# Top-64 attention: lower masks by an add, the 64th score picked for two tiles at a time, later requests for the next head's scores

**Trace summary.** One profiled execution on the slowest core, in us unless ns is written; L12 is line 12 of the kernel. 1 busy time (PEld: TensorE's weight loads), 2 busy tenths in 40 slices (PEclk: granted clock), 3 DMA queues, 4 the chain that ended last, 5 costly groups with the idle time before them and its releaser, 6 DMA issues.

```text
span 1744.2 us, 22328 instructions
## 1 busy us (share of the span) xinstructions
PE 1336.2 (77%) x5296; PEld 574.6 (33%) x5296; DVE 1129.9 (65%) x5369; ACT 845.9 (48%) x1540; POOL 672.6 (39%) x343
## 2 busy tenths in 40 slices
PE   6794378777777877787778777787863679999987
PEld 2451022222222222222222223222221345555664
DVE  4536877776786677767676676677527755553645
ACT  5324356454655555555455545545421247776241
POOL 0300766565655555655565556555610100000000
PEclk9796578877887788778777787888776889999978
DMA  7014000000000000000000000000000031110001
GB/s 277 0 52 144 1 10 13 15 10 10 14 14 10 9 18 10 9 9 18 10 9 9 17 12 9 10 19 1 1 11 9 1 98 45 44 44 18 1 1 49
DMA packets 34513, 46.25 MB, mean 27 GB/s; under 512 B 5187, under 2 KB 27253, under 8 KB 33653
## 3 DMA queue, kind: packets, MB, share of 16 engines
q1 hardware_dynamic: 34420, 45.32, 7.9%
HBM read 36.39 MB, written 8.91 MB: 26 GB/s over the span
## 4 chain that ended last, share of the span: by engine, by line
PE 46%; DVE 32%; ACT 9%; issue 8%; POOL 2%; DMA 1%; SPq 1%; ACTq 0%; DVEq 0%; POOLq 0%; another core or an unknown queue 0%
PE wide L571 5%; DVE work L1454 5%; DVE work L1512 5%; PE wide L495 4%; PE wide L614 4%; DVE work L1511 4%; PE wide L612 4%; PE bank L801 4%; PE wide L590 4%; PE wide L611 3%; PE bank L634 3%; PE wide L488 3%; DVE work L1469 3%; ACT work L1028 3%; PE wide L791 2%
## 5 line engine op out<-in xcount | busy, mean ns | idle before, releaser
L1267 POOL TENSOR_SCALAR work<-work 128x1024 uint8<-128x1024 f32 x128 | 474.4, 3706 | 202.5 <-DVE work L1472 186.0
L1454 DVE MAX8 work<-work 128x8 f32<-128x64 f32 x2048 | 315.8, 218 | 8.3 <-ACT work L1028 8.3
L571 PE MATMUL wide<-work,w_conv2T 128*128 128x512 bf16 x512 | 204.4, 503 | 92.7 <-ACT work L1028 62.7
L1035 ACT ACTIVATE sq<-work 128x1024 bf16<-128x1024 f32 x128 | 146.1, 1141 | 236.6 <-DVE work L1527 236.6
L1467 DVE TENSOR_SCALAR work<-below,work 128x9 f32<-128x9 f32 x128 | 36.0, 281 | 259.7 <-PE wide L590 140.1
L590 PE MATMUL wide<-w_qkvT,halved 128*128 128x512 bf16 x256 | 114.6, 543 | 115.7 <-POOL w_qkvT L1258 115.7
L1258 POOL TENSOR_SCALAR w_qkvT<-work 128x1024 uint8<-128x1024 f32 x128 | 143.4, 1121 | 73.6 <-DVE work L1527 64.7
L1469 DVE MAX8 work<-wide 128x8 f32<-128x1024 f32 x128 | 156.6, 1223 | 0.0
L1028 ACT ACTIVATE work<-wide 128x1024 f32<-128x1024 f32 x128 | 131.1, 1024 | 50.8 <-POOL work L1267 28.5
L1044 ACT ACTIVATE w_qkvT<-work 128x1024 bf16<-128x1024 f32 x128 | 146.8, 1147 | 0.0
L1052 ACT ACTIVATE xin<-wide 128x512 f32<-128x512 f32 x128 | 76.0, 594 | 136.9 <-PE wide L614 136.9
(11 more groups left out here) (293 smaller groups left out, 2026.7 us busy)
## 6 DMA issues: line engine op xcount, KB each, us to landing
work<-bk_dram SPq DMA_DIRECT2D x64, 96.0 KB
bk_dram<-work SPq DMA_DIRECT2D x8, 384.0 KB, 5.7
w_conv2T<-bq_dram SPq DMA_DIRECT2D x64, 48.0 KB
work<-dq_dram SPq DMA_DIRECT2D x64, 48.0 KB
work<-dk_dram SPq DMA_DIRECT2D x64, 48.0 KB
vB<-in_ctxV SPq DMA_DIRECT2D x1, 2176.0 KB, 8.8
ctxT<-in_ctxT SPq DMA_DIRECT2D x1, 2048.0 KB, 17.8
work<-bk_dram SPq DMA_DIRECT2D x32, 64.0 KB
```

Of the source, the lines that this page charges most:

```text
L571: return nc.tensor.matmul(dst[:, 512 * hh:512 * hh + 512], b_q[:, j, k * P:(k + 1) * P], b_k[:, j, 512 * hh:512 * hh + 512], start=True, s ...
L1267: nc.gpsimd.tensor_scalar(unsel_top[:, j % 2 * 4 + k, :], b_x[:, j % 2 * 4 + k, :], b_ext[:, j % 2, k, 10:11], -STEEP, ALU.subtract, ALU.m ...
L1454: return nc.vector.max(b_cand[:, j % 2, :, blk * TB + k], runs[:, :, blk, :])
```

**Timings so far.**

| what | before |
|---|---|
| median of 3 runs | 1743.4 us (1741.25 to 1747.95) |
| profiled execution | 1746.0 us, span 1744.2 us, granted TensorE clock 0.813 |
| TensorE matmuls busy | 1336.2 us (77%) |
| VectorE busy | 1129.9 us (65%) |
| ScalarE busy | 845.9 us (48%) |
| GpSimd busy | 672.6 us (39%) |

**Task.**

```python
def cross_attention(query, key, value, Wq, Wk):
    q = split_heads(einsum('bsd,ed->bse', query, Wq))
    k = split_heads(einsum('bsd,ed->bse', key, Wk))
    v = split_heads(value)
    scores = einsum('bhqa,bhka->bhqk', q, k) * DH ** -0.5
    soft = softmax(scores)
    vals, idx = top_k(soft, 64)
    hard = zeros_like(soft).at[..., idx].set(vals)
    w = hard / (hard.sum(-1, keepdims=True) + 1e-9)
    return einsum('bhqv,bhva->bhqa', w, v)

x = x + linear_attention_and_mlp_0(layernorm(x))
x = x + cross_attention(layernorm(x), ctx, ctx, Wq, Wk)
x = x + ffn_0(layernorm(x))
x = x + attention_1(layernorm(x))
x = x + cross_attention_1(layernorm(x), ctx, ctx)
x = x + experts_1(layernorm(x))
```

**Change tried.** The lower mask adds instead of subtracting, and the picked score is stored negated for it. The pick is split: the next 8 scores are taken tile by tile (`b_next8`), and the rest, with other instructions, for two tiles at once (`b_least`). TensorE's `b_below` waits for `b_next8`. TensorE asks for the next head's scores after the turns of k = 1 and 3 and then twice among the attend products, ScalarE copies them from k = 2 on and copies the row of head j-3 at k = 0. GpSimd copies the values after the first two upper masks. Semaphores of the splits are shared by two stages.

```diff
@@ sync
-                sp.wait_ge(sem("b_part3"), g + 1)
+                sp.wait_ge(sem("part3"), g + 1)
...
@@ tensor
             def b_below(i, j, k):
 
-                wait(pe, "b_least", i * 16 + (4 * j + k))
+                wait(pe, "b_next8", i * 16 + (4 * j + k))
...
-                    if more and k >= 1:
-                        b_scores(*nxt, k - 1)
+                    if more and k % 2:
+                        b_scores(*nxt, k // 2)
                 if one:
                     b_shifts(*one)
-                if more:
-                    b_scores(*nxt, 3)
-                if two:
-                    for kt in range(CTB):
-                        b_attend(*two, kt)
+                for k in range(2, TB):
+                    if more:
+                        b_scores(*nxt, k)
+                    if two:
+                        for kt in range(4 * k - 8, 4 * k - 4):
+                            b_attend(*two, kt)
@@ scalar
                     if two:
                         b_weights(*two, 2 * k)
+                    if three and k == 0:
+                        b_out_row(*three)
                     if one and k >= 1:
                         b_total(*one, k - 1)
                     if two:
                         b_weights(*two, 2 * k + 1)
-                    if more and k >= 1:
-                        b_copy(*nxt, k - 1)
-                    if three and k == 1:
-                        b_out_row(*three)
+                    if more and k >= 2:
+                        b_copy(*nxt, k - 2)
                 if one:
                     b_total(*one, 3)
                     b_shift_row(*one)
                 if more:
+                    b_copy(*nxt, 2)
                     b_copy(*nxt, 3)
@@ gpsimd
                 nc.gpsimd.tensor_scalar(unsel_top[:, j % 2 * 4 + k, :], b_x[:, j % 2 * 4 + k, :], b_ext[:, j % 2, k, 10:11],
-                                        -STEEP, ALU.subtract, ALU.mult).then_inc(sem("b_unsel"), 1)
+                                        -STEEP, ALU.add, ALU.mult).then_inc(sem("b_unsel"), 1)
...
             for head in range(HEADS):
-                b_values(head)
                 b_above_of(head, 0)
                 b_above_of(head, 1)
+                b_values(head)
@@ vector
-            def b_least(i, j, k):
-
-                h, n = j % 2, 4 * j + k
-                dve.wait_ge(sem("b_below"), i * 16 + (n + 1))
-                dve.wait_ge(sem("b_signs"), i * 16 + (n + 1))
-                skip = stepped(nc.vector.tensor_scalar(b_skip[:, k % 2, :], below[:], b_ext[:, h, k, 9:10], MARK,
-                                                       ALU.is_gt, ALU.mult))
-                next8 = stepped(nc.vector.max(b_ext[:, h, k, 1:9], wide[1][:]))
+            def b_next8(i, j, k):
+
+                dve.wait_ge(sem("b_below"), i * 16 + (4 * j + k + 1))
+                gate(1)
+                nc.vector.max(b_ext[:, j % 2, k, 1:9], wide[1][:]).then_inc(sem("b_next8"), 1)
+
+            def b_least(i, j, u):
+
+                n, ext = 4 * j + 2 * u, b_ext[:, j % 2, 2 * u:2 * u + 2]
+                dve.wait_ge(sem("b_signs"), i * 16 + (n + 2))
+                skip = stepped(nc.vector.tensor_tensor(b_skip[:, u], below[:].unsqueeze(1).broadcast_to([P, 2, 9]),
+                                                       ext[:, :, 9:10].broadcast_to([P, 2, 9]), ALU.is_gt))
                 after(skip)
-                after(next8)
-                nc.vector.tensor_tensor_reduce(out=b_pick[:, k % 2, :], in0=b_skip[:, k % 2, :], in1=b_ext[:, h, k, 0:9],
-                                               scale=1.0, scalar=MARK, op0=ALU.add, op1=ALU.max,
-                                               accum_out=b_ext[:, h, k, 10:11]).then_inc(sem("b_least"), 1)
+                dve.wait_ge(sem("b_next8"), i * 16 + (n + 2))
+                after(stepped(nc.vector.scalar_tensor_tensor(out=b_pick[:, u], in0=b_skip[:, u], scalar=-MARK,
+                                                             in1=ext[:, :, 0:9], op0=ALU.mult, op1=ALU.subtract)))
+                nc.vector.tensor_reduce(ext[:, :, 10], b_pick[:, u], AX.X, ALU.min).then_inc(sem("b_least"), 2)
...
                     if one and k >= 1:
-                        b_least(*one, k - 1)
+                        b_next8(*one, k - 1)
+                    if one and k == 2:
+                        b_least(*one, 0)
+                if one:
+                    b_next8(*one, 3)
                 if three:
                     b_output(*three)
                 if one:
-                    b_least(*one, 3)
+                    b_least(*one, 1)
...
-            link(nc.vector.tensor_tensor(same, log[:, :, 0:9], log[:, :, 10:11].broadcast_to([P, HEADS * TB, 9]), ALU.is_equal))
+            link(nc.vector.tensor_tensor(same, log[:, :, 0:9], log[:, :, 10:11].broadcast_to([P, HEADS * TB, 9]), ALU.add))
+            link(nc.vector.tensor_scalar(same, same, 0.0, None, ALU.is_equal))
```

More of the change, by code:

```diff
@@ L220, in decoder @@
         b_oT = w["projT"][:].rearrange("p a d -> p (a d)")
-        b_skip = b.take(2, 9)
-        b_pick = b.take(2, 9)
+        b_skip = b.take(2, 2, 9)
+        b_pick = b.take(2, 2, 9)
         b_all = b.take(4, TB)
@@ L439, in _ @@
                 dst = (dq_dram, dk_dram)[m % 2][:, chunk * P:(chunk + 1) * P, :]
-                sp.wait_ge(sem("d_part3"), m + 1)
+                sp.wait_ge(sem("part3"), len(B_UNITS) + m + 1)
                 sp.dma_start(dst.rearrange("a r s -> r a s"), d_part[:, m % 4]).then_inc(sem(f"stored{m % 4}"), 16)
@@ L1013, in b_split1 @@
                 nc.scalar.activation(b_part[:, g % 4, 0, :], half(g // 2 % 2, g % 2), ACT.Copy,
-                                     scale=DH ** -0.5 if B_UNITS[g][0] else 1.0).then_inc(sem("b_part1"), 1)
+                                     scale=DH ** -0.5 if B_UNITS[g][0] else 1.0).then_inc(sem("part1"), 1)
             b_split1(0)
@@ L1020, in _ @@
                 act.wait_ge(sem("b_rest"), g + 1)
-                nc.scalar.activation(b_part[:, g % 4, 1, :], b_rest[:, g % 2, :], ACT.Copy).then_inc(sem("b_part2"), 1)
+                nc.scalar.activation(b_part[:, g % 4, 1, :], b_rest[:, g % 2, :], ACT.Copy).then_inc(sem("part2"), 1)
             def b_copy(i, j, k):
@@ L1140, in _ @@
                         act.wait_ge(sem(f"stored{m % 4}"), B_STORED + 16 * (m // 4))
-                    nc.scalar.activation(d_part[:, m % 4, 0, :], d_val[:, m % 2, :], ACT.Copy).then_inc(sem("d_part1"), 1)
+                    nc.scalar.activation(d_part[:, m % 4, 0, :], d_val[:, m % 2, :], ACT.Copy).then_inc(sem("part1"), 1)
                 if m >= 1:
                     act.wait_ge(sem("d_rest"), m)
-                    nc.scalar.activation(d_part[:, (m - 1) % 4, 1, :], d_rest[:, (m - 1) % 2, :], ACT.Copy).then_inc(sem("d_part2"), 1)
+                    nc.scalar.activation(d_part[:, (m - 1) % 4, 1, :], d_rest[:, (m - 1) % 2, :], ACT.Copy).then_inc(sem("part2"), 1)
             for n in range(4):
@@ L1424, in b_split3 @@
             def b_split3(g):
-                dve.wait_ge(sem("b_part2"), g + 1)
+                dve.wait_ge(sem("part2"), g + 1)
                 nc.vector.tensor_tensor(b_part[:, g % 4, 2, :], b_rest[:, g % 2, :], b_part[:, g % 4, 1, :],
-                                        ALU.subtract).then_inc(sem("b_part3"), 1)
+                                        ALU.subtract).then_inc(sem("part3"), 1)
             for g in range(len(B_UNITS)):
@@ L1432, in _ @@
                     b_split3(g - 2)
-                    dve.wait_ge(sem("b_part3"), g - 1)
-                dve.wait_ge(sem("b_part1"), g + 1)
+                    dve.wait_ge(sem("part3"), g - 1)
+                dve.wait_ge(sem("part1"), g + 1)
                 nc.vector.scalar_tensor_tensor(out=b_rest[:, g % 2, :], in0=half(g // 2 % 2, g % 2),
@@ L1756, in _ @@
                 if 1 <= m <= C * B * 2:
-                    dve.wait_ge(sem("d_part1"), m)
+                    dve.wait_ge(sem("part1"), len(B_UNITS) + m)
                     if m >= 3:
-                        dve.wait_ge(sem("d_part3"), m - 2)
+                        dve.wait_ge(sem("part3"), len(B_UNITS) + m - 2)
                     nc.vector.tensor_tensor(d_rest[:, (m - 1) % 2, :], d_val[:, (m - 1) % 2, :], d_part[:, (m - 1) % 4, 0, :],
@@ L1762, in _ @@
                 if m >= 2:
-                    dve.wait_ge(sem("d_part2"), m - 1)
+                    dve.wait_ge(sem("part2"), len(B_UNITS) + m - 1)
                     nc.vector.tensor_tensor(d_part[:, (m - 2) % 4, 2, :], d_rest[:, m % 2, :], d_part[:, (m - 2) % 4, 1, :],
-                                            ALU.subtract).then_inc(sem("d_part3"), 1)
+                                            ALU.subtract).then_inc(sem("part3"), 1)
             v4 = d_v.rearrange("p (b h q e) -> p b h q e", b=B, h=H, q=TB)
```

**After the run.** Change in run time: -5.7%.

The kernel after takes 1643.8 us (median of 4 runs, 1642.1 to 1647.0), the kernel before 1743.5 us beside it. The ratio is 0.9428, 95% interval 0.9404 to 0.9451, about 100 us less.

What follows compares the result with a forecast made beforehand. No engine was taken as full; each head's loop of waits between engines bounds the stage. Savings of 3.5 us x 32 = 112 us, less 4 us kept back, give 1743 - 108 = 1635 us, range 1580 to 1690.

Steps and rivals of the forecast that it cites:

- the row copy: TensorE's idle before the turn back, waiting for ScalarE's row copy: an earlier copy removes most of 2.2 us a head, 1.8 us.
- the last sign: The last pick's 3.30 us wait for the last sign: moved scores and an earlier maximum save 1.5 us a head.
- the pick's short instructions: VectorE's short pick instructions, now two sets for four tiles, save about 0.2 us a head.
- the add: GpSimd's lower mask falls from 3.71 to 1.12 us, 331 us less, little on the path; mostly pays for picking in pairs.
- 4 kept back: Of the 112 us gain, 4 us withheld for attend products that now carry two score pairs.
- another way to lose: Third upper mask late for TensorE, denser attend phase delays next head's first mask: 1 us a head beyond gains, 1775 us; slower 0.06.

**Why the forecast of the time held and its terms did not.**

The forecast was 1635 us (1580 to 1690) and faster; 1643.8 us was measured. The direction, the size and the first cause were right; the other terms came out otherwise. In us, the forecast was 58 for the row copy, 48 for the last sign, 6 for the pick's short instructions, nothing for the add, less 4 kept back; the runs gave 94, 0, -13 and 18. That the totals, 108 and 99, lie so close is luck: the errors offset one another.

**The main cause is one wait of TensorE: the turn back of an older head waited for ScalarE's row copy, which stood behind a copy of scores in ScalarE's order.** With the row copy moved alone, from the end of k = 1 to k = 0, the kernel took 1648.4 us against 1742.3 us, 94 us where the whole change gave 100 us. (The forecast had the copy come up to three ScalarE instructions earlier; it is six: a sign, a total, three exponentials and the copy of scores.)

- **The row copy, forecast at 1.8 us a head, 58 us: right cause, too small.** It measured 94 us, 2.9 us a head. The forecast counted the idle time only: 17.8 us in eight heads, 2.2 us each (68.4 us over all 32), and took most of that. It left out what TensorE does behind the gap. In the head looked at, the matmuls of the scores ahead of the gap ran at 2.4 GHz (0.59 us for two), the gap was 2.37 us, and the turn back and the next mask's products behind it ran at 1.2 GHz (1.89 us instead of 1.06 us, 1.04 instead of 0.60, 1.06 instead of 0.59). With the row copy moved the granted clock of that phase was 0.90 instead of 0.77, and over all heads the median matmul of the turn back took 258 ns instead of 370 ns. Over the whole span the same 5,296 matmuls were busy 1283.1 us instead of 1336.2 us: 53 us of the 98 us by which the profiled spans differ are faster matmuls, 45 us are less idle time. The Trainium skill, in "TensorE: Matmul & The Clock Gate", Part 1, says that a clock gate passes half or all of TensorE's clock by how busy it has lately been; the trace agrees in that the matmuls behind the gap took up to twice as long. Less idle time did not bring the clock back in every run: with the scores and their copies moved alone TensorE idled 63 us less, its matmuls were busy 1342.4 us, and the gain was 42 us.
- **The last sign, forecast at 1.5 us a head, 48 us, for scores moved and the maximum taken ahead of the sign: this step failed.** With the whole order of work moved (row copy, later scores and copies, values after two masks) the kernel took 1648.1 us, with the row copy alone 1648.4 us: the later scores and copies add nothing to it. VectorE's waits for signs were 115.8 us before, 99.5 us with the row copy alone and 104.6 us with the whole order. The split pick, which takes the maximum ahead of the sign, brought them to 9.0 us, but VectorE's waits for TensorE's masked products were then 136.8 us. The two kinds of wait together came to 117 us with single picks, adding masks and the same order (94.1 + 22.7), and that kernel was the faster one, so the wait changed its name. The maximum ahead of the sign was run only together with the pairs.
- **The pick's short instructions, forecast at 0.2 us a head in favour of pairs: wrong sign.** With order and add but single picks the kernel took 1630.5 us, with picks in pairs 1643.8 us: the pairs cost 13 us. The forecast had named another way to lose, the third upper mask coming later than TensorE wants it, at 1 us a head and as the unlikely side. The traces put the loss elsewhere. From VectorE's first reduction of the pivots to their last scaling a head took 11.96 us with single picks and 12.57 us with pairs (means over 31 heads); the rest of a head's round, the picking phase, took 18.57 and 18.41 us (over 30). So the pairs lose about 19 us in the pivots and give back about 5 us in the picking. At the start of the pivots two lower masks now run back to back on GpSimd, and the VectorE scaling of 128x4 that meets the second one (L1498) takes 1031 ns instead of 156 ns, while the one ahead of it takes 652 instead of 900 ns: 0.62 us a head. With single picks, then in the kernel after:

```profile
L1498 DVE TENSOR_SCALAR work<-work x30: 155/156/157, 231.7 to 1118.1; 128x4 f32<-128x4 f32 x30
```

```profile
L1498 DVE TENSOR_SCALAR work<-work x30: 1030/1031/1033, 231.9 to 1130.8; 128x4 f32<-128x4 f32 x30
```

This is read from the two traces; no run takes the second mask away alone.

- **The add, forecast as off the path and as paying for the pairs: right, and short of one gain.** Alone it left the kernel at 1750.3 us against 1743.8 us (ratio 1.0041, 1.0014 to 1.0068), though GpSimd was rid of 308 us. With pairs kept and masks subtracting again the kernel took 1753.2 us, 109 us more. What the forecast left out is that in the denser order with single picks the masks do reach the path: there the add gave 18 us (1648.1 to 1630.5). The 7 us that it cost alone fit the first scaling of the pivots on VectorE, which took 906 ns instead of 612 ns: in the head looked at the negation starts the mask 0.29 us later (895.20 instead of 894.91), and 30 x 0.29 = 9 us. That is read from the trace and was not tried.
- **The 4 us kept back for the attend products** are below what these runs tell apart; the row copy with and without the later scores measures the same.

In sum: row copy 94 us, the rest of the order 0 us, the add 18 us, the pairs -13 us, 99 us. The terms hold for steps taken in this order. The add was worth -7 us in the order of before, 18 us in the new one and 109 us with pairs; and whether the later scores are worth nothing beside adding masks too was not run.

**What to carry to other kernels.**

Look for the copy that another engine waits for and that stands behind a copy nobody needs yet; the wait's price is its length plus the time that TensorE then spends at the lower clock, which here was as much again for one wait and nothing for another, so read both from the trace. An engine with 40% busy time and an instruction three times too slow can be worth nothing until the order around it gets denser, so a change of several parts should be tried part by part: two lines brought 94 us, and one part cost 13 us. Batching short instructions also batches what they release, here two masks back to back; check what that meets on the other engines.

**What the runs showed of the hardware.**

GpSimd's mask with a subtract took 3.71 us (3705 to 3718 ns) and with an add 1.12 us (1120 to 1122 ns), same shape and types, in all 128 instructions of the kernel before and of the kernel after. VectorE's 128x4 f32 scalings (0.16 us when free) are held by these masks, and they come free within 0.02 us of the end of an adding mask: in the kernel after two masks ran from 853.84 to 856.17, and the scalings ended at 854.98 (the first mask ends at 854.96) and 856.19.

```profile
853.84 2.33 POOL L1269 TENSOR_SCALAR work<-work 128x1024 uint8<-128x1024 f32 x2 [4.19 <-DVE work L1480]
...
854.33 0.65 DVE L1495 TENSOR_SCALAR work<-work 128x4 f32<-128x4 f32 x1
...
855.16 1.03 DVE L1498 TENSOR_SCALAR work<-work 128x4 f32<-128x4 f32 x1
```

Of the kernel before, the same two scalings under one subtracting mask:

```profile
891.20 3.71 POOL L1267 TENSOR_SCALAR work<-work 128x1024 uint8<-128x1024 f32 x1 [2.15 <-DVE work L1472]
...
891.71 0.63 DVE L1489 TENSOR_SCALAR work<-work 128x4 f32<-128x4 f32 x1
...
892.52 0.16 DVE L1492 TENSOR_SCALAR work<-work 128x4 f32<-128x4 f32 x1
```

The first ended at 892.34, 1.14 us after the mask began, and the second ran freely at 892.52 while the mask had until 894.91. So a subtracting mask of 3.71 us held VectorE for 1.14 us only; the second scaling took 159 to 165 ns in all 30 heads. The Trainium skill, in "SBUF — State Buffer", section "Who interferes with whom", says that a VectorE tensor_scalar in one of its two-port modes uses a port pair that GpSimd shares, and that whoever issues first has the pair for its whole instruction while the other is fully blocked. The adding masks agree (freed within 0.02 us of their ends), the subtracting one differs, and there the measurement decides.
